# Gated cross-attention and expert block: other places for a chunk's statistics, weight pieces, an outer variance and the last chunk's chain

### What does this kernel compute?

```
def _moe_layer(x, rw, rb, g, b, w1, b1, w2, b2):          # 4 layers, 4 experts, top 2
    logits = einsum('bsh,he->bse', x, rw) + rb
    vals, idx = top_k(softmax(logits), 2)
    vals = vals / vals.sum(axis=-1, keepdims=True)
    xhat = layernorm(x)
    xe = xhat[None] * g[:, None, None, :] + b[:, None, None, :]
    h = gelu(einsum('ebsh,ehf->ebsf', xe, w1) + b1[:, None, None, :])
    y = einsum('ebsf,efh->ebsh', h, w2) + b2[:, None, None, :]
    comb = einsum('bsk,bske->bse', vals, one_hot(idx, 4))
    return einsum('bse,ebsh->bsh', comb, x[None] + y)
...
    # _L0_xattn_ref(tgt, memory): tgt 32 x 56 x 128, memory 32 x 1500 x 128
    x = _ln(tgt + sa, ln1_g, ln1_b)                        # sa: self attention, diagonal only
    a = softmax(einsum('bhnd,bhmd->bhnm', qh, kh) / sqrt(d))   # 8 heads of 16
    ca = einsum('bhnm,bhmd->bhnd', a, vh) @ mha_out_w.T + mha_out_b
    x = _ln(x + ca, ln2_g, ln2_b)
    ff = relu(x @ lin1_w.T + lin1_b) @ lin2_w.T + lin2_b   # 128 -> 512 -> 128
    return _ln(x + ff, ln3_g, ln3_b)
...
    x = x + tanh(g_xattn[0]) * _L0_xattn_ref(_layernorm(x), ctx_1024, ...)
    x = x + tanh(g_ffn[0]) * _L0_ffn_ref(_layernorm(x), ...)
```

### Which lines change?

No instruction's work changes; 14 places in the lists of PE, ACT, DVE and GpSimd do.

- GpSimd: the first two weight pieces of layer 1 come later, and the gate of group 0 and the routing of chunks 1 and 2 come ahead of them; the outer scale of chunk 3 comes ahead of the gaps of chunk 1.
- ACT and PE: the first dense slice is computed one sequence earlier, so each slice of chunk 0 moves up by one place (with other PSUM banks and a wait on one activation in place of four); the last attention chunk's steps stand earlier in the dense stage; outer_norm of the last chunk stands ahead of gate(1).
- DVE: the last chunk's residual comes ahead of the third variance of chunk 0, the outer residual of chunk 0 ahead of the dense residual of chunk 1, and the statistics of chunk 0 for layer 1 stand behind expert 2 of group 1 where they stood behind expert 3.

```diff
--- before.py
+++ after.py
@@ -320,7 +320,7 @@
 
         def dense_bank(c, q):
 
-            return q % 2 if c else (5, 6, 7, 0)[q]
+            return q % 2 if c else (7, 5, 6, 7)[q]
 
         def dense_back(c):
 
@@ -611,16 +611,16 @@
             scale(LN_OUTER, 1)
             scale(LN_THREE, 3)
             gaps(0)
-            split_ready(1)
-            split_piece(1, 0)
             weigh_experts(0, 0)
             first_routing(1)
             scale(LN_OUTER, 2)
+            split_ready(1)
+            split_piece(1, 0)
+            first_routing(2)
+            scale(LN_OUTER, 3)
+            gaps(1)
+            weigh_experts(1, 1)
             split_piece(1, 1)
-            first_routing(2)
-            gaps(1)
-            scale(LN_OUTER, 3)
-            weigh_experts(1, 1)
             first_routing(3)
 
             def pieces(l, k0, k1):
@@ -783,6 +783,8 @@
                 probabilities(b, 0, par)
                 if b:
                     copy_sums(b - 1)
+                if b == B - 1:
+                    dense_hidden(0, 0)
                 if part == 1:
                     tokens_copy(c, ASK_BANK)
                 if part == 3:
@@ -791,7 +793,7 @@
                     value_copy(b + 1, 1 - par, 0, 1)
                 probabilities(b, 1, 1 - par)
                 if b == B - 1:
-                    dense_hidden(0, 0)
+                    dense_hidden(0, 1)
                 else:
                     value_copy(b + 1, 1 - par, 1, 2)
                     if part == 2:
@@ -805,8 +807,8 @@
 
             for b in range(B):
                 sequence(b, b % 2)
-            dense_hidden(0, 1)
             dense_hidden(0, 2)
+            dense_hidden(0, 3)
             copy_sums(B - 1)
             nc.scalar.activation(gap[:, :], gap[:, :], ACT.Gelu)
 
@@ -830,17 +832,18 @@
 
                 normalise(LN_OUTER, c, lambda t, i: x_tm[:, t, :], y_tm)
 
-            dense_hidden(0, 3)
-            for q in range(FT):
-                dense_hidden(1, q)
+            dense_hidden(1, 0)
+            dense_hidden(1, 1)
+            tokens_copy(CHUNKS - 1, LAST_BANK)
+            dense_hidden(1, 2)
+            dense_hidden(1, 3)
             third_norm(0)
-            tokens_copy(CHUNKS - 1, LAST_BANK)
+            second_norm(CHUNKS - 1)
             dense_hidden(2, 0)
-            second_norm(CHUNKS - 1)
             dense_hidden(2, 1)
+            second_gained(CHUNKS - 1, LAST_BANK)
             dense_hidden(2, 2)
             dense_hidden(2, 3)
-            second_gained(CHUNKS - 1, LAST_BANK)
             outer_norm(0)
             dense_hidden(3, 0)
             third_norm(1)
@@ -893,8 +896,8 @@
                             outer_norm(2)
                     if second:
                         if e == 0:
+                            outer_norm(CHUNKS - 1)
                             gate(1)
-                            outer_norm(CHUNKS - 1)
                         if e == 2:
                             split_xt(2, 2)
                     if l == 0 and g == 2:
@@ -1196,12 +1199,12 @@
                 e_statistics(c, lambda i: y_tm[:, T0[c] + i, :])
 
             dense_residual(0)
+            asked_residual(CHUNKS - 1, LAST_BANK)
             third_variances(0)
-            asked_residual(CHUNKS - 1, LAST_BANK)
             tile_statistics(CHUNKS - 1)
             token_variances(LN_TWO, CHUNKS - 1)
+            outer_residual(0)
             dense_residual(1)
-            outer_residual(0)
             third_variances(1)
             routing_statistics(0)
             dense_residual(2)
@@ -1289,7 +1292,7 @@
                             split_xt(p[0], p[2])
                     if second and e == 0:
                         routing_statistics(CHUNKS - 1)
-                    if second and e == 3:
+                    if second and e == 2:
                         e_statistics(f[0], lambda i: y_grp[:, i, :])
                     if g == 0 and 0 < l < LAYERS - 1 and e == 1:
                         copy_b1(l + 1, 6)
@@ -1560,8 +1563,8 @@
                     if c == 0:
                         pe.wait_ge(w_loaded, 16)
                     pe.wait_ge(x2_tr_evac, (2, 2, 3, 4)[c])
-                if k == 4:
-                    pe.wait_ge(ff1_act, 4)
+                if k == 3:
+                    pe.wait_ge(ff1_act, 1)
                 if k >= 6:
                     pe.wait_ge(ff1_act, k - 1)
                 mm(bank[dense_bank(c, q)][:, 0:NT[c] * P], l1_s[:, q * P:(q + 1) * P], f_t[:, late_cols(c)]).then_inc(ff1_mm, 1)
@@ -1619,7 +1622,7 @@
                         asked_features(c, ASK_BANK)
                     value_tiles(b + 1, 1 - par, 0, 2, 4)
                 else:
-                    dense_rows(0, 0)
+                    dense_rows(0, 1)
 
                 scores(b, par, 1)
                 if more:
@@ -1638,7 +1641,7 @@
                     maxima(6)
                 weighted(b, par, 0, par, 2, 4)
                 if not more:
-                    dense_rows(0, 1)
+                    dense_rows(0, 2)
                 if more:
                     pe.wait_ge(v_done, b * GROUPS + (GROUPS + 2))
                     value_tiles(b + 1, 1 - par, 2)
@@ -1652,7 +1655,10 @@
                     maxima(10)
                 weighted(b, par, 1, 1 - par)
                 if not more:
-                    dense_rows(0, 2)
+                    dense_rows(0, 3)
+                if more and not keys:
+                    pe.wait_ge(v_done, b * GROUPS + 2 * GROUPS)
+                    dense_rows(0, 0)
                 if keys:
                     pe.wait_ge(k_done, b * GROUPS + (2 * GROUPS + 1))
                     key_rows(b + 2, par, 1)
@@ -1689,22 +1695,21 @@
                     last = mm(dst, lo, rw_hi[:, cols], False, True)
                 last.then_inc(logit_mm, 1)
 
-            dense_rows(0, 3)
+            dense_rows(1, 0)
             dense_out(0)
-            dense_rows(1, 0)
+            project(CHUNKS - 1, LAST_BANK)
+            dense_tokens(0)
             dense_rows(1, 1)
-            dense_tokens(0)
+            asked_tokens(CHUNKS - 1, LAST_BANK)
             dense_rows(1, 2)
-            project(CHUNKS - 1, LAST_BANK)
             dense_rows(1, 3)
-            asked_tokens(CHUNKS - 1, LAST_BANK)
+            dense_out(1)
             dense_rows(2, 0)
-            dense_out(1)
             dense_rows(2, 1)
-            dense_tokens(1)
+            asked_features(CHUNKS - 1, LAST_BANK)
             dense_rows(2, 2)
             dense_rows(2, 3)
-            asked_features(CHUNKS - 1, LAST_BANK)
+            dense_tokens(1)
             dense_out(2)
             for q in range(FT):
                 dense_rows(3, q)
```

### Where does the old version spend its time?

The page is one execution under the profiler, slowest core; times in us unless marked ns, Lnnn a source line. Parts: engine busy times, 40 slices in busy tenths (PEclk is TensorE's granted clock), DMA queues, the critical chain, the costliest instruction groups (busy, mean ns, idle before and its releaser), DMA issues.

```text
span 863.1 us, 35657 instructions
## 1 busy us (share of the span) xinstructions
PE 819.4 (95%) x15738; PEld 598.6 (69%) x15738; DVE 630.4 (73%) x1335; ACT 588.9 (68%) x980; POOL 569.7 (66%) x870
## 2 busy tenths in 40 slices
PE   4899999999999999999999988869999999999997
PEld 3567767777776767676776546657778778877875
DVE  6656788666667666676766268867989889988875
ACT  3655666566566666666664559857778887888884
POOL 6655768566675656656677559776988888877110
PEclk9999999999999999999999999989999999999999
DMA  8312121212212121221200200001101010000000
GB/s 276 114 39 75 39 75 39 75 40 74 65 50 74 40 74 43 71 75 39 75 3 8 95 1 3 2 1 50 39 13 51 2 50 2 2 2 2 14 10 23
DMA packets 12169, 39.39 MB, mean 46 GB/s; under 512 B 1128, under 2 KB 6632, under 8 KB 10992
## 3 DMA queue, kind: packets, MB, share of 16 engines
q1 hardware_dynamic: 11584, 36.31, 12.7%
q10 hardware_dynamic: 432, 0.81, 0.3%
HBM read 36.20 MB, written 0.92 MB: 43 GB/s over the span
## 4 chain that ended last, share of the span: by engine, by line
PE 75%; DVE 15%; POOL 4%; ACT 3%; issue 2%; DMA 1%; DVEq 0%; POOLq 0%; ACTq 0%
PE psum L1317 63%; PE psum L1424 7%; DVE part_max L978 5%; PE psum L1401 3%; DVE q_region L1220 2%; ACT q_region L872 1%; ACT q_region L867 1%; POOL z_grp L571 1%; DVE neg L985 1%; DVE stats L939 1%; DMA x_tm<-in_x 1%; DVE neg_max L983 1%; PE psum L1675 1%; DVE b_parts L1116 1%; PE psum L1332 0%
## 5 line engine op out<-in xcount | busy, mean ns | idle before, releaser
L978 DVE TENSOR_REDUCE part_max<-psum 112x2 f32<-112x1000 f32 x192 | 230.5, 1201 | 123.9 <-PE psum L1317 123.8
L438 POOL TENSOR_TENSOR q_region<-q_region,ones 128x500 f16<-128x500 f32 x96 | 100.1, 1043 | 144.3 <-ACT q_region L685 144.3
L1220 DVE TENSOR_TENSOR q_region<-q_region 128x512 f16<-128x512 f32 (+1 forms) x256 | 167.8, 695 | 33.7 <-ACT q_region L867 32.5
L752 ACT ACTIVATE q_region<-psum 125x1792 f32<-125x1792 f32 x96 | 159.7, 1663 | 47.7 <-PE psum L1317 47.7
L872 ACT ACTIVATE q_region<-psum,b_fold 128x512 f32<-128x512 f32 (+1 forms) x256 | 157.4, 641 | 45.5 <-PE psum L1317 41.3
L1317 PE MATMUL psum<-q_region 128*128 128x128 f16 (+2 forms) x1728 | 156.4, 249 | 0.0
L867 ACT CAST q_region<-q_region 128x512 f16<-128x512 f32 (+1 forms) x256 | 138.9, 573 | 0.0
L1317 PEld LDWEIGHTS psum<-q_region 128*128 128x128 f16 x1728 | 115.2, 98 | 32.3 <-issue 0.8
L1317 PEld LDWEIGHTS psum<-q,q_region 32*125 32x125 f32 x3072 | 106.0, 185 | 0.2
L1317 PE MATMUL psum<-q,q_region 32*125 32x112 f32 x3072 | 105.3, 269 | 0.0
L1424 PE MATMUL psum<-q_region 125*32 125x56 f32 x6144 | 102.6, 215 | 0.4 <-issue 0.4
(11 more groups left out here) (187 smaller groups left out, 1529.1 us busy)
## 6 DMA issues: line engine op xcount, KB each, us to landing
t<-in_ctx_t SPq DMA_DIRECT2D x32, 750.0 KB, 4.4
w_raw<-in_w SPq DMA_DIRECT2D x8, 1024.0 KB, 5.8
x_tm<-in_x SPq DMA_DIRECT2D x4, 224.0 KB, 6.6
x_tm<-in_x SPq DMA_DIRECT2D x1, 896.0 KB, 5.2
squares_s<-in_squares ACTq DMA_DIRECT2D x1, 576.0 KB, 4.8
dense_s<-in_dense SPq DMA_DIRECT2D x1, 512.0 KB, 10.8
out<-x_tm SPq DMA_DIRECT2D x2, 256.0 KB, 2.3
out<-x_tm SPq DMA_DIRECT2D x2, 192.0 KB, 2.9
```

The source lines that it names most:

```text
L438: T(k16[par][:, keys], k32[par][:, keys], ones32[:, 0:1].to_broadcast([P, KW]), mul).then_inc(k16_done, 1)
L752: nc.scalar.activation(probs[ring][0:KP, :, :], psum[0:KP, 0:STRIPS, 0:QW], ACT.Exp).then_inc(prob_done, 1)
L978: V.tensor_reduce(out=part_max[0:PAIR, st:st + 2, r], in_=psum[0:PAIR, 5:7, 0:KW], axis=AX.X, op=ALU.max).then_inc(max_read, 1)
L1220: V.tensor_tensor(h_lo[par][:, q, 0:n], h32[par][:, q, 0:n], h_hi[par][:, q, 0:n], sub).then_inc(hlo_done, 1)
```

### How long did it take before?

| | |
|---|---|
| median of 3 runs | 864.98 us (864.90 to 866.07) |
| time of the profiled execution | 864.9 us |
| its span in the trace | 863.1 us |
| PE busy | 819.4 us (95%) |
| PE weight loads | 598.6 us (69%) |
| DVE busy | 630.4 us (73%) |
| ACT busy | 588.9 us (68%) |
| GpSimd (POOL) busy | 569.7 us (66%) |
| chain that ended last | PE 75%, DVE 15%, POOL 4%, ACT 3%, issue 2%, DMA 1% |

### What was expected?

PE's order of work, 95% busy, was taken to set the end, so only removed PE waits pay: 1.0 + 1.5 + 1.7 + 4.0 + 0.3 = 8.5 us, 865.0 to 856.5 us, range 851.5 to 861.5 us.

### Faster or slower?

New time over old: 0.9900, so faster.

The kernel after takes 856.17 us (median of 5 runs, 854.33 to 857.16). The kernel before, in 5 runs, took 864.90 us (861.63 to 866.07). The ratio is 0.9900, with a 95% interval of 0.9877 to 0.9923, so between 6.7 and 10.6 us are gone. The profiled execution after took 854.33 us, with a span of 852.5 us. It is the fastest of its five, and the profiled one before (864.9 us, span 863.1 us) is the middle one of its five, so the two traces lie further apart than the medians.

A forecast was written before the change was run, and what follows sets the result against it.

The forecast's parts named there:

- The first dense product in the wait for the shift: PE's 1.3 us wait for the shift gets the first dense matmul put in front of it: about 1.0 us back.
- a kept clock: Outside the sum and without a stated place: a clock that stays granted may add 2 us of saving.
- The last chunk's chain earlier in the dense stage: PE's 2.2 us wait for dense activations, behind the scalar engine's last-chunk chain: earlier projection, tokens and features save about 1.5 us.
- The first weight piece behind the routing of chunk 1: PE's 1.7 us wait for z_grp stood behind a weight piece GpSimd now does after this normalisation: all 1.7 us saved.
- The statistics one expert earlier: PE's 6.8 us wait for the last chunk's low part: statistics could run 5.1 us sooner on DVE, counted as 4.0 us.
- 0.3 for the clock: In the long-wait stretch, clock granted at 0.74: a shorter wait may save part of that, 0.3 us added.
- the slower side: DVE blocks at the moved statistics, low parts come late, PE waits before every output of this group: about 868 us; slower 0.07.
- the moved piece: It keeps the last first-layer normalisation on GpSimd until about the same point relative to PE; statistics must wait, so 4.0 us.

### Why was the prediction right in time, and where its terms were off?

The forecast of 856.5 us met 856.17 us measured. The main cause is the one it named: PE waits in the dense stage and in layer 0 (the first four expert groups) shrank, and PE, which set the end, came sooner to the same work. Of the 10.6 us between the two profiled spans, 7.5 us is idle time of PE (43.7 us before, 36.2 after); the other 3.1 us is busy time (819.4 and 816.3 us for the same 15738 matmuls), which fits what the clock gave back in the terms below (1.9 us behind the shift, 0.4 to 1.1 us behind the long wait). The time is followed below from the product on PE that spreads the shift of the last attention sequence to the third transposition for layer 1, called the mark. PE reaches the mark 129.52 us after that product in place of 140.01, and the rest takes 251.0 us in place of 251.1. That is 10.5 us in one pair of traces, against 8.7 us between the medians and an interval of 6.7 to 10.6 us. So the sum of 8.5 us agrees with the medians to 0.2 us, but not with the traces, and its terms were off both ways: that it came so close is partly luck. The terms below add up to 10.1 us; the last 0.4 us has no place.

**The first dense product in the wait for the shift: 1.0 us forecast, 3.0 in the trace.** This term was off most. The forecast counted only the product of 1.1 us that fills the wait; it allowed 2 us more for a kept clock, without a place and outside the sum. With that part alone put into the kernel before, PE transposed chunk 0 for the first layer 2.99 us sooner in the trace; the timed runs hold 2.4 us at most. With an extra copy of the product there, whose result nobody reads, chunk 0 still came 1.93 us sooner. Ahead of the shift PE had been busy for only 1.44 of 3 us. In the next 3 us its granted clock was 0.58, and 32 score products took 1.90 us. With the place filled, the clock stayed at 1.00 and they took 1.06 us. The Trainium skill (TensorE: Matmul & The Clock Gate, What's actually happening) has two states, 1.2 and 2.4 GHz, chosen by how busy PE has been; the trace agrees, with 0.50 from 579 to 584 us before (behind the long wait) and 1.00 from 480 to 570 us. One trace of the kernel before is kept. At another place of the same list (near 33 us), where the order of work is the same in all kernels, the clock fell in three of eight traces and stayed in five, so the 1.9 us need not be there in every run.

**The last chunk's chain earlier in the dense stage: 1.5 us forecast, 1.95 measured.** From the shift's product to the transposition of chunk 0 for the first layer it took 38.87 us with only the dense slices moved, and 36.92 us with the whole change; the difference is this term. The wait for dense activations went from 2.2 to 0.5 us. No run moved this chain alone; it is a difference of two traces.

**The first weight piece behind the routing of chunk 1: 1.7 us forecast, 1.8 measured.** With only that piece put back, PE's wait of 1.67 us for z_grp (the normalised chunk 1, which PE transposes) came back and the mark was 1.79 us later. The long wait behind it did not swallow the gain (3.56 us against 3.53): where the piece stands now, GpSimd would otherwise have stood 2.44 us for DVE.

**The statistics one expert earlier: 4.0 us, and 0.3 for the clock, forecast; 3.4 measured together.** With only the statistics put back, the mark was 3.37 us later. The mechanism was as told: they start GpSimd's normalisation and copy, and on these hangs the wait before the last chunk's logits, which fell from 6.78 to 3.53 us. But they came 3.4 us sooner and not 5.1, because DVE, in order, stood 2.48 us at them for the last first-layer normalisation. The forecast had seen that stall and taken 1.1 us off for it; they lost 1.7. The mechanism that the forecast gave for the slower side is this same stall. It was real and small: one PE wait of 0.60 us for low parts appeared, and from chunk 2's transposition to chunk 3's it took 16.07 us, and 15.30 with the statistics put back. Of the 3.37 us, 2.5 lie ahead of the logits and 0.9 behind them, where the clock is lower after the wait. That is more than the 0.3 us forecast, but it varies: from the logits to the transposition of chunk 1 for layer 1 it took 13.47 us with the whole change, and 13.88 to 14.56 us in four kernels with the statistics in the old place.

**A cost that the forecast left out.** GpSimd's second weight piece now stands beside the low parts of expert 0 of group 1. They took 3.61 us, and PE waited 1.62 us before the output of expert 1, in place of 0.80 before. With the piece moved on, that wait was 0.86 us.

**What keeps the rest of the long wait.** The forecast blamed the moved piece, which keeps GpSimd's normalisation late. That was only a part. With GpSimd's second weight piece put behind that normalisation DVE no longer stood, and the mark came 1.26 us sooner, but the wait stayed at 3.61 us because the piece now delayed the next normalisation. With it behind the copy too, the mark came 1.97 us sooner and the wait was 2.66 us. There GpSimd stands 1.21 us for DVE's statistics, so the remainder is read as the length of the chain. The four low parts in it took 3.46 us while GpSimd split a weight piece (3.37 us in the kernel before, beside the same split); the four ahead of them, beside short instructions of GpSimd and the start of its normalisation, took 1.96 us. That normalisation took 2.30 us, and the one during which DVE stood took 1.73. This agrees with the Trainium skill (SBUF — State Buffer, Who interferes with whom), by which a DVE instruction with two SBUF inputs contends with a GpSimd one that reads SBUF. Both a slower DVE and a slower GpSimd show here. Whether the chain shortens without the piece beside it was not tried.

### What carries over to other kernels?

Price a filled PE wait by the work that fills it and by the matmuls behind it: where the granted clock falls after the wait, read the same matmuls at both levels and add the difference. Whether it falls can change from run to run, so give that term a range. Moving a step earlier on one engine is worth only the distance to the next thing that it waits for, so look up when that ends, and put side work of the feeding engine into time in which it would stand anyhow. Where whole runs spread by more than the effect, count from a fixed event in each trace: here equal stretches agreed within 0.1 us, but for the one in which the clock came back (0.7 us).

### What did the runs show of the hardware?

- In the kernel before, PE's clock fell after a wait of only 1.29 us for the shift, with short waits around it (1.44 us busy of 3); after a wait of 1.74 us in the dense stage it stayed at 1.00.
- With the same order of work and the same PE waits (1.02 and 1.25 us near 33 us), the granted clock stayed at 1.00 in one trace and was 0.53 in another.
- An extra product whose result nobody reads, put into the wait for the shift, made what followed 1.93 us earlier in the trace, though it took PE 1.1 us. The timed runs with it (ratio 0.9963 to 1.0004) leave a gain open.
- Four subtractions of 128x384 on DVE took 3.46 and 3.61 us beside a weight split on GpSimd, and 1.96 us beside short GpSimd instructions.
